# A dense expert stage whose routing weights reach the partitions by DMA

**Profile.** How to read it: one execution, slowest core, us unless ns; L and a number is a source line. 1 busy time by engine, 2 the same in 40 slices (tenths; PEclk the granted TensorE clock), 3 DMA queues, 4 the chain that set the end, 5 groups by cost and what they waited for, 6 DMA issues and landing times.

```text
span 1136.9 us, 16388 instructions
## 1 busy us (share of the span) xinstructions
PE 958.0 (84%) x4714; PEld 754.8 (66%) x4714; DVE 787.3 (69%) x2517; ACT 673.8 (59%) x1327; POOL 648.4 (57%) x606
## 2 busy tenths in 40 slices
PE   4999999998979999999963999992688727999980
PEld 3888888867767787777732777882466515877860
DVE  6677777847677787777743677774489644777765
ACT  3565666577736666776631666773478504766763
POOL 1566656653325658888883456664137771656671
PEclk9999999999999999999975999997799867999995
DMA  9970000000000000000016666753101135667727
GB/s 318 411 325 1 0 0 0 1 1 0 1 1 1 1 1 15 18 21 18 18 40 215 215 206 237 237 176 124 36 27 44 47 123 180 237 224 244 245 83 231
DMA packets 44925, 122.88 MB, mean 108 GB/s; under 512 B 8240, under 2 KB 21168, under 8 KB 38960
## 3 DMA queue, kind: packets, MB, share of 16 engines
q1 hardware_dynamic: 34864, 101.24, 25.0%
q0 software_dynamic: 9984, 20.73, 5.7%
HBM read 31.25 MB, written 42.27 MB: 65 GB/s over the span
## 4 chain that ended last, share of the span: by engine, by line
PE 50%; POOL 17%; DVE 10%; DMA 9%; issue 9%; ACT 4%; POOLq 0%; DVEq 0%; SPq 0%; ACTq 0%
PE bank L850 12%; PE bank L846 12%; PE bank L847 12%; POOL slot_rows L506 7%; DMA y_rows<-ysb,to_row 6%; POOL y_rows L537 5%; PE bank L854 5%; PE bank L911 3%; POOL lo L474 2%; POOL rstd L449 2%; DVE lo L1927 1%; DMA y_pairs<-y_rows 1%; PE bank L1125 1%; DVE work L1580 1%; PE bank L867 1%
## 5 line engine op out<-in xcount | busy, mean ns | idle before, releaser
L474 POOL TENSOR_TENSOR lo<-work,hi 128x512 fp32r<-128x512 f32 (+1 forms) x176 | 227.4, 1292 | 139.1 <-ACT hi L622 138.2
L537 POOL DMA_INDIRECT y_rows<-ysb,to_row x184 | 194.6, 1058 | 150.1 <-DVE ysb L1896 99.7
L622 ACT ACTIVATE hi<-work 128x512 fp32r<-128x512 f32 (+1 forms) x176 | 111.0, 631 | 81.2 <-DVE work L1523 80.7
L1514 DVE TENSOR_TENSOR work<-work,bank 128x512 f32<-128x512 f32 (+1 forms) x176 | 120.1, 682 | 54.8 <-ACT work L628 52.6
L506 POOL DMA_INDIRECT slot_rows<-row,pos x128 | 126.7, 990 | 36.0 <-issue 30.9
L846 PE MATMUL bank<-xh,w_high 128*128 128x512 f32 (+1 forms) x352 | 142.6, 405 | 2.3 <-ACT work L628 1.5
L1927 DVE TENSOR_TENSOR lo<-work,hi 128x512 fp32r<-128x512 f32 x184 | 127.2, 693 | 20.5 <-ACT hi L722 16.5
L850 PE MATMUL bank<-xl,w_high 128*128 128x512 f32 (+1 forms) x352 | 140.1, 398 | 0.0
L847 PE MATMUL bank<-xh,w_low 128*128 128x512 f32 (+1 forms) x352 | 140.1, 398 | 0.0
L720 ACT ACTIVATE work<-bank,staged 128x512 f32<-128x512 f32 x184 | 129.8, 706 | 6.6 <-PE bank L850 6.3
L1523 DVE TENSOR_TENSOR work<-work,bank 128x512 f32<-128x512 f32 (+1 forms) x176 | 120.6, 685 | 17.7 <-PE bank L911 6.6
(11 more groups left out here) (234 smaller groups left out, 2242.6 us busy)
## 6 DMA issues: line engine op xcount, KB each, us to landing
staged<-experts SPq DMA_DIRECT2D x46, 1028.0 KB, 5.0
slot_rows<-row SPq DMA_DIRECT2D x1, 19008.0 KB, 51.3
xg<-slot_rows SPq DMA_DIRECT2D x46, 264.0 KB, 3.9
y_pairs<-y_rows SPq DMA_DIRECT2D x16, 512.0 KB, 5.1
experts_raw<-w_all SPq DMA_DIRECT2D x2, 2048.0 KB, 14.0
y_rows<-ysb,to_row POOLq DMA_INDIRECT x184, 3.0
w_raw<-w_all SPq DMA_DIRECT2D x4, 520.0 KB, 8.2
slot_rows<-row,pos POOLq DMA_INDIRECT x128, 2.3
```

The source lines that it names most:

```text
L474: nc.gpsimd.tensor_tensor(lo[0:M, n, :], work[0:M, 1, n, :], hi[0:M, n, :].bitcast(F32), ALU.subtract).then_inc(s_ul, 1)
L537: nc.gpsimd.indirect_dma_start(y_rows[:], bass.IndirectOffsetOnAxis(to_row[:, t % 4, b:b + 1], 0), ysb[:, t % 2, b, :], None).then_inc(m_s ...
L622: A(hi[0:M, n, :], work[0:M, 1, n, :], ACT.Copy).then_inc(s_uh, 1)
L1514: V.tensor_tensor(S, S, UP[(p + k) % 2][0:M, :], ALU.mult).then_inc(s_t, 1)
```

**Old kernel.**

- time, median of 3: 1134.12 us (1128.97 to 1134.86)
- the profiled execution, its own time: 1138.83 us
- its span in the trace: 1136.9 us
- TensorE matmul (PE) busy: 958.0 us, 84%
- VectorE (DVE) busy: 787.3 us, 69%
- ScalarE (ACT) busy: 673.8 us, 59%
- GpSimd (POOL) busy: 648.4 us, 57%

**Task.**

```
x = layernorm(x)                                     # (4096, 128)
rw, sel = top_k(softmax(x @ gate_w.T), 2); rw = rw / rw.sum()
combine[n, sel] = rw                                 # (4096, 16)
g, h = split(einsum('nd,edf->nef', x, w_gate_up))    # 16 experts of 64
h = silu(g) * h
expert_out = einsum('nef,efd,ne->nd', h, w_down, combine)
shared = silu(x @ shared_w_gate.T) * (x @ shared_w_up.T) @ shared_w_down.T
out = expert_out + shared * sigmoid(x @ shared_gate_w.T)
x = x_before + 0.5 * out
```

**Change tried.** For groups 1 to 7 of the first stage the matmul that repeats the routing weights is left out. ScalarE copies the 17 transposed rows to SBUF, SyncE stores them in DRAM and loads them back in 18 transfers, each of which repeats one row over 64 partitions; they lie in the part of experts_raw that is unused at that time. Silu is written back into the gate bank, VectorE multiplies it by the weight (SBUF) and then by up (PSUM), and gate and up have rings of three banks. The weights are no longer split into a high and a low part for these groups, normalisation and routing of a group are placed earlier, and the statistics of group 1 come ahead of the blocks of group 0. The clearing of slot_rows stands behind the last of these loads on SyncE's queue. Some semaphores of first loads are merged, and the loop over groups is unrolled.

```diff
+SPREAD_OF = [(0,), (1, 2), (3, 4, 5), (6, 7, 8)]
...
+    comb_rows = nc.dram_tensor("comb_rows", (2 * (E0 + 1), GTOK), F32)
...
+        def gate_a(g, k):
+            return [bank[1], bank[0], bank[5]][(N0 * (g - 1) + k) % 3]
+
+        def up_a(g, k):
+            return [bank[3], bank[2], bank[7]][(N0 * (g - 1) + k) % 3]
+
+        def spread_a(k):
+            if k < PAIRS:
+                return experts_raw[:, k, 0:H1]
+            return experts_raw[:, 0, 2 * H1:3 * H1]
+
+        def spread_sem(k):
+            return [k in blocks for blocks in SPREAD_OF].index(True)
+
+        def chained(r):
+            return r * K0C - max(0, min(r, GROUPS) - 1)
...
+            def spread_group(g):
+                p = g % 2
+                rows_of = comb_rows[p * (E0 + 1):(p + 1) * (E0 + 1), :]
+                sp.wait_ge(s_ct, g + 1)
+                sp.dma_start(rows_of, comb_bc[0:E0 + 1, p, :]).then_inc(s_cw, 16)
+                sp.wait_ge(s_cw, 16 * g)
+                for k in range(PAIRS + 1):
+                    if g >= 2:
+                        sp.wait_ge(s_t, (g - 1) * N0 + k + 1 if k < PAIRS else g * N0)
+                    for h in (0, 1):
+                        e = min(2 * k + h, E0)
+                        sp.dma_start(spread_a(k)[h * F0:(h + 1) * F0], rows_of[e:e + 1, :].broadcast_to([F0, GTOK]))\
+                            .then_inc(s_sp[spread_sem(k)], 16)
+
+            for g in range(1, GROUPS):
+                spread_group(g)
             sp.wait_ge(s_row0, 1)
             zeros = row[:].rearrange("p b j c -> p (b j c)").unsqueeze(1).broadcast_to([P, SLOT_ROWS // P // (ROW_RING * TILES), ROW_RING * TILES * ROW])
             sp.dma_start(slot_rows[:].rearrange("(p n a) c -> p n (a c)", p=P, a=ROW_RING * TILES // BLOCKS), zeros).then_inc(s_zero, 16)
...
+            def low_a(g, k):
+                M, n = rows(k), slot0(g % 2, k)
+                pool.wait_ge(s_uh, g * N0 + k + 1)
+                nc.gpsimd.tensor_tensor(lo[0:M, n, :], work[0:M, 1, n, :], hi[0:M, n, :].bitcast(F32),
+                                        ALU.subtract).then_inc(s_ul, 1)
+
+            def back_a(g):
+                for k in range(N0):
+                    if k == (2 if g else 4) and g < GROUPS - 1:
+                        route_exp(g + 1)
+                    if k == 7 and g < GROUPS - 2:
+                        scale_and_shift(g + 2, g % 2)
...
+                    low_a(g, k)
+
             def front0(m, r, g, p):
                 scale_and_shift(m, p)
                 route_exp(r)
+                scale_and_shift(1, 1)
...
-            ffn_groups(pool, 0, 0, 0, ffn0, none, to=0)
+            for g in range(GROUPS):
+                back_a(g)
...
+            def take_comb_rows(r):
+                act.wait_ge(r0["combT"], r + 1)
+                A(comb_bc[0:E0 + 1, r % 2, :], RB[0:E0 + 1, :], ACT.Copy).then_inc(s_ct, 1)
+
+            def back_a(g):
+                def high(k):
+                    M, n = rows(k), slot0(g % 2, k)
+                    act.wait_ge(s_u, g * N0 + k + 1)
+                    if soon0(g % 2, k) and not (g == 0 and k < 3):
+                        act.wait_ge(s_dn, g * N0 + k - 2)
+                    A(hi[0:M, n, :], work[0:M, 1, n, :], ACT.Copy).then_inc(s_uh, 1)
+
+                for k in range(N0):
+                    M = rows(k)
+                    act.wait_ge(s_gate, g * N0 + k + 1)
+                    if g == 0:
+                        A(work[0:M, 0, slot0(0, k), :], GATE[k % 2][0:M, :], ACT.Silu).then_inc(s_silu, 1)
+                    else:
+                        A(gate_a(g, k)[0:M, :], gate_a(g, k)[0:M, :], ACT.Silu).then_inc(s_silu, 1)
+                    if g == 0 and k == 0:
+                        normed(1, 1, 1, s_shift, s_xn)
...
+                    if k == (5 if g else 7) and g < GROUPS - 1:
+                        take_comb_rows(g + 1)
...
+                high(N0 - 1)
+                if g == GROUPS - 1:
                     ahead0(0, 0)
...
+            def gate_up_a(g, k):
+                if k >= N0:
+                    g, k = g + 1, k - N0
+                if g == 0:
+                    return up0(0, 0, 0, k)
+                M, n, c, p = rows(k), g * N0 + k, (g - 1) * N0 + k, g % 2
+                if k == 0:
+                    pe.wait_ge(s_xl, g + 1)
+                if c < 2:
+                    pe.wait_ge(s_silu, n - 1)
+                elif c == 2:
+                    pe.wait_ge(s_u, N0)
+                else:
+                    pe.wait_ge(s_t, n - 2)
+                three(gate_a(g, k)[0:M, :], up_w(w0h, k, True), up_w(w0l, k, True), xh[:, p, :], xl[:, p, :],
+                      True, True).then_inc(s_gate, 1)
+                if c < 2:
+                    pe.wait_ge(s_t, n - 1)
+                elif c > 2:
+                    pe.wait_ge(s_u, n - 2)
+                three(up_a(g, k)[0:M, :], up_w(w0h, k, False), up_w(w0l, k, False), xh[:, p, :], xl[:, p, :],
+                      True, True).then_inc(s_up, 1)
+
+            def comb_rows_T(r):
+                pe.wait_ge(r0["comb"], r + 1)
+                transpose4(RB, lambda j: cm[:, j, 0:E0 + 1].bitcast(F32), E0 + 1).then_inc(r0["combT"], 1)
+
+            def back_a(g):
+                p = g % 2
+                for k in range(N0):
+                    if g == 0 and k + 1 < N0:
+                        spread0(0, 0, 0, k + 1)
+                    if g < GROUPS - 1 or k + 2 < N0:
+                        gate_up_a(g, k + 2)
+                    if k:
+                        down0(g, p, k - 1)
+                    elif g:
+                        down0(g - 1, 1 - p, N0 - 1)
+                    if g == 0 and k == 0:
+                        front_T(1, 1)
+                    if g == 0 and k == 1:
+                        logits0(1, 1, 1)
+                    if k == (4 if g else 6) and g < GROUPS - 1:
+                        comb_rows_T(g + 1)
...
+            def comb_whole(s, src, w):
+                V.tensor_scalar(cm[:, :, 0:w].bitcast(F32), src, 0.5, None, ALU.mult).then_inc(s["comb"], 1)
+                yield
...
-                assert ch.n == K0C, ch.n
+                if 0 < r < GROUPS:
+                    yield from comb_whole(r0, tab(7, E0 + 1), E0 + 1)
+                else:
+                    yield from comb_parts(ch, r0, tab(7, E0 + 1), E0 + 1)
+                assert ch.n == chained(r + 1) - chained(r), ch.n
...
                 dve.wait_ge(s_x1, 16)
+                all_of(stats(Chain(dve, r0["chain"], chained(1)), 1, 1, 1))
...
+            def back_a(g):
+                p, at = g % 2, 0 if g else 2
+                routing = iter(())
+                if g < GROUPS - 1:
+                    routing = route0(Chain(dve, r0["chain"], chained(g + 1), 2), g + 1)
+                for k in range(N0):
+                    M, n, kc = rows(k), slot0(p, k), min(k, PAIRS)
+                    S, U = work[0:M, 0, n, :], work[0:M, 1, n, :]
+                    dve.wait_ge(s_silu, g * N0 + k + 1)
+                    if g == 0:
+                        dve.wait_ge(s_up, k + 1)
+                        V.tensor_tensor(S, S, UP[k % 2][0:M, :], ALU.mult).then_inc(s_t, 1)
+                    else:
+                        dve.wait_ge(s_sp[spread_sem(kc)], 16 * 2 * g * len(SPREAD_OF[spread_sem(kc)]))
+                        V.tensor_tensor(S, gate_a(g, k)[0:M, :], spread_a(kc)[0:M], ALU.mult).then_inc(s_t, 1)
+                    if at < k <= at + 4:
+                        pairs(routing, None)
+                    if g == 0:
+                        dve.wait_ge(s_cb, kc + 1)
+                    else:
+                        dve.wait_ge(s_up, g * N0 + k + 1)
+                    dve.wait_ge(s_t, g * N0 + k + 1)
+                    if soon0(p, k) and not (g == 0 and k < 3):
+                        dve.wait_ge(s_ul, g * N0 + k - 2)
+                    by = CB2[kc % 2] if g == 0 else up_a(g, k)
...
+                        add_out(g - 1, g)
+                    if k == 10 and g < GROUPS - 2:
+                        split(g + 2, p)
+                    if at <= k <= at + 4:
+                        pairs(routing, None)
+                    if k == at + 4:
+                        all_of(routing)
+                    if k == 6 and g < GROUPS - 2:
+                        all_of(stats(Chain(dve, r0["chain"], chained(g + 2)), g + 2, g + 2, p))
...
-            ffn_groups(dve, 0, 0, 0, back0, finish, to=0)
+            for g in range(GROUPS):
+                back_a(g)
+            finish(GROUPS - 1, GROUPS - 1, GROUPS - 1)
```

More of the change, by code:

```diff
@@ L216, in program @@
         B_ROWS = SMALL_AT["bqa_row"][0] - ATTN0_AT
-        s_small, s_small2, s_sel_raw = sem("s_first_small_loaded"), sem("s_small_loaded"), sem("s_sel_loaded")
-        s_x0, s_x1 = sem("s_first_x_loaded"), sem("s_x_loaded")
+        s_first, s_small2, s_sel_raw = sem("s_first_loads"), sem("s_small_loaded"), sem("s_sel_loaded")
+        s_x1 = sem("s_x_loaded")
```

(125 more changed lines are left out.)

**Estimate beforehand.** TensorE was taken to bound the first dense stage, busy all 30 us of each window, before and after. Removal 14.5 us less deductions of 2.5 gave 12 us less: 1122 us predicted, range 1114 to 1131; faster 0.79, same 0.15, slower 0.06.

**After the run.** Change in run time: -1.0%.

| | before | after |
|---|---|---|
| time, median of 6 | 1131.55 us (1127.74 to 1134.86) | 1120.76 us (1116.88 to 1122.14) |
| ratio, 95% interval | | 0.9897 (0.9872 to 0.9923) |
| the profiled execution, its own time | 1138.83 us | 1122.14 us |
| its span | 1136.9 us | 1120.4 us |

A forecast was written before the change was run, and what follows sets the result against it.

The forecast's parts named there:

- 0.23 us from start to start: First dense stage, TensorE: one 512-column matmul starts every 0.23 us and nothing waits.
- The removal term: First dense stage, groups 1 to 7: 63 spreading matmuls removed, all on the path, 63 x 0.23 = 14.5 us gained.
- as the forecast said it would: TensorE: the spreading matmul takes 0.32 us behind transposes, 0.22 us plainly; the next matmul would inherit that price.
- The step that failed: Gate and up banks, first stage: the third bank changes no count of work; TensorE had no wait for larger rings to remove.
- Both deductions: First stage: 1.5 us for group 1's earlier statistics and 1 us of waiting in group 0, together 2.5 us off the gain.
- The 1.5 us for moving the statistics of group 1 ahead: Ahead of the first block's product: four times 0.28 and 0.16 us, some 1.5 us, counted as lost.
- The 1 us of waiting for group 1's weights: Group 0: only four blocks, about 9.2 us, between copy and next group's first block; 1 us of waiting counted.
- the 8 to 10 us taken as a bound: Weights' store and load in series: 8 to 10 us, from loads of 264 to 512 KB landing in 3.9 to 5.1 us.
- The named danger: Eighteen loads queue, each group's first product waits 3 us: 21 us against 14.5, about 1141 us; slower overall given 0.06.
- That the clearing costs nothing late: The 51.3 us clearing moves beside the attention stage, which has no other transfers, at no cost.

**Why the prediction was right, and where its terms missed.**

**The time and the direction were right: 1122 us forecast, 1120.76 us measured.** The main cause of the gain is that 63 matmuls are gone from a stage that TensorE sets, and that the third PSUM banks for gate and up keep it from waiting for them at the shorter block. When the 63 matmuls were put back into the changed kernel, where nothing read their results, the group period went from 25.37 to 27.00 us and the time to 1133.95 us, no faster than the kernel before (1131.64 us). With two banks instead of three the changed kernel took 26.95 to 26.99 us a group and 1128.91 us.

**What one matmul is worth.** The forecast took 0.23 us from start to start. The trace has 0.230 us on the mean, before and after, at a granted clock of 1.00, 2.4 GHz. The Trainium skill, "TensorE: Matmul & The Clock Gate", section "Wait — 56ns, not 53.3ns?", has 215.7 ns for 512 columns at that clock; this stage is some 6% slower for each start, and the trace decides.

**The removal term was too large.** The forecast was 63 x 0.23 = 14.5 us, 2.07 us a group. Taking the matmuls out of the changed kernel instead of leaving them in is worth 219.7 - 208.5 = 11.2 us of the stage. Within one group the nine removed matmuls took 2.31 us, as three of them stood behind transposes and took 0.32 us each. Of this 0.22 us passed on to the matmuls that now stand there, as the forecast said it would, which leaves 2.09 us, the size that was forecast. What the forecast did not have is the 0.30 us a group of a new wait: GpSimd's raising to a power for the routing, 1.64 us, stands in the shorter block ahead of a low part, and TensorE waits for it. With 0.11 us elsewhere, 0.08 us of it at the logits, that leaves 1.68 us, close to the 1.70 us by which the period fell.

**The step that failed: the third banks were called worthless.** The forecast said that TensorE had no wait for larger rings to remove. This was true of the profile before and false of the kernel that the change makes. With the matmuls out of the kernel before and its two banks kept, a group took 26.08 us, TensorE waited for silu and for VectorE's product, and the stage became 7.1 us shorter instead of 12.1 us. With two banks in the changed kernel a group took 26.95 to 26.99 us, gate and up waited for VectorE's products 55 times from 60 to 215 us, against none with three banks, and the time was 1128.91 us. The forecast compared means, 2.07 us for TensorE in a block and 1.37 us for VectorE; bursts of statistics, routing and normalisation put single products and silus later than that, and with a third bank TensorE did not wait for them. The path over DMA is also what makes these banks available: in the code, banks 5 and 7, the third ones for gate and up, are the two that held the repeated weights before. Silu in place, which frees the gate bank later, was not separated, and three banks with the old order of routing and normalisation were not run, so that whether the earlier order is needed beside them is not shown.

**Both deductions were too large.** The 1.5 us for moving the statistics of group 1 ahead (four times 0.28 and 0.16 us add up to 1.76 us, a slip) do not show: with the matmuls put back the stage took 219.7 us, against 220.6 us before. The 0.9 us between them are about what the granted clock gave: from 30 to 32 us it was 0.54 before and 0.95 there (0.80 in the changed kernel), by an estimate 2 x 0.41 = 0.8 us of work at full clock. The 1 us of waiting for group 1's weights did not occur: the store and the first block's two loads took about 6.5 us, not the 8 to 10 us taken as a bound, and the weights lay ready 1.9 us ahead of their reader. So 11.2 us stand where 14.5 - 2.5 = 12 us were forecast: a term that was too large and deductions that were too large cancelled, and that the sum came so close is luck.

**The DMA path and the clearing.** The named danger, loads that queue behind each other, did not come: VectorE's product with the loaded weights waited for silu and for no transfer. That the clearing costs nothing late was right, and on this queue the late place is needed (another queue was not tried): with the clearing ahead of the loads the 34 KB store of group 1 waited behind its 19 MB, VectorE waited 28.7 us for the weights, and the kernel took 1152.12 us, slower than before. The Trainium skill, "DMA: Bandwidth & Descriptors", section "Queues, rings and completion order", says that each DMA engine takes the descriptors of a ring in order; this run agrees, with 33.3 us from the issue of the store to the first load, against 2.9 us in the changed kernel. Holding the clearing back in the kernel before changed nothing clear of the noise (ratio 0.9999).

**What stays open.** The profiled pair differs by 4.4 us outside the stage, of which 2.5 us were not traced and 1.9 us lie in the attention stage. There the granted clock of the execution before fell in the first step (the window, busy time by engine, then the clock, 0.57 here):

```profile
250.00:252.00 2.00, 2.00 (x9) 1.79 (x8) 0.06 (x1) 0.28 (x1) 0.39 (x2) 0.57 0.00 0
```

After, it stayed at 1.00 in that step, with the same 1.99 us of idle TensorE ahead of it. The runs do not tie this to the change: of the seven profiled executions that step took 12.65 us in the changed kernel and in its form with two banks, and 14.3 us in the other five, the changed kernel with the matmuls put back and its form with the clearing early among them. The medians, 10.8 us apart, bear out no gain beyond the stage.

**What to carry to other kernels.**

Where an engine issues without a gap, price an instruction by the distance between two starts, not by its duration, and follow what the gap behind it passes on to the next one. "No engine waits" holds for the block as it is: once a block becomes shorter, look at the bursts of the other engines one by one, since a ring that was deep enough may no longer be; here removal without the third banks gave 7.1 of 12.1 us at best. When a result leaves PSUM, ask who can use its banks: here the full gain needed both. A small transfer on which the path depends should stand ahead of a large one on the same queue; here the other order cost 31 us.

**What the runs showed of the hardware.**

A transfer that repeats one 2 KB row over 64 partitions (128 KB) landed in 3.0 us, and the issue of eighteen took 11.4 us; with these loads the DMA share was 0.24 and 0.35 in the two windows, and VectorE's products were no slower (684 to 686 ns before, 685 ns after). After TensorE's 26 us of waiting in the run with the clearing early, its matmuls started 0.43 us apart for 5.7 us, at a granted clock of 0.50 (1.2 GHz), before they returned to 0.23 us. ScalarE's silu from a PSUM bank into the same bank took 579 ns, against 593 ns into SBUF.
